# Decoder layer on one core: two-stage query projection, and energies and skip in one TensorE product of 192 columns

### Which function is being tuned?

```python
# 1: latent attention, 32 heads, latent of 4, q latent of 12
C_q  = ln(x) @ Wq_d + bq_d            # 512 -> 12
C_kv = ln(x) @ Wkv_d + bkv_d          # 512 -> 4
q = (C_q @ W_qk + b_qk).reshape(b, s, 32, 4)
attn = softmax(einsum('bqhd,bkd->bhqk', q, C_kv) / 2)
x = x + (attn @ (C_kv @ Wv_u + bv_u) per head) @ Wo + bo
# 2: cross attention over the sequence of 64 as channels; up = ln(x) is (b, 64, 512), down = ctx is (b, 64, 128)
q = Wq @ up;  k = Wk @ down;  v = Wv @ down;  skip = Wskip @ up
x = x + skip + softmax(q.T @ k / 8) @ v.T   (transposed back)
# 3: ffn
x = x + ln(x) @ W.T + bias + sum_n lora(n)
```

### What was edited?

The folded query weight and its preparation are gone. A first stage multiplies each 128-row chunk of the normed x with a padded 32-column weight (12 query latents, 4 key latents) into its own 32 partitions; ScalarE copies the 128 x 128 result out with the bias added; a second stage multiplies that with one 128 x 132 weight that holds four copies of W_qk and of an identity, so the four chunks are summed there. VectorE casts the first bf16 part from PSUM and makes the remainder; GpSimd keeps the other two parts. The skip weight scaled by the reciprocal deviation, plus identity, is now made on GpSimd as 64 columns beside the 128 columns of g, and the energies' product has 192 moving columns, its results in four PSUM banks instead of two; ScalarE copies the skip columns out to SBUF behind the exponentials, and the separate skip product is gone. The maximum of the energies is two reductions instead of one. To free banks, the phase-3 value sums and the transposed maxima move into the banks of `wide0`.

```diff
@@ sync
-            sp.dma_start(wqd[:], ...Wq_d...).then_inc(s["ld_wqd"], 16)
-            sp.dma_start(w13[0:QL, :], io["L0_attn_W_qk"]).then_inc(s["ld_qk"], 16)
...
+            sp.wait_ge(s["pads"], 1)
+            sp.dma_start(wlat[:, :, 0:QL], ...Wq_d...).then_inc(s["ld_lat"], 16)
+            sp.dma_start(wlat[:, :, QL:QL + LAT], ...Wkv_d...).then_inc(s["ld_lat"], 16)
+            for c in range(DC):
+                sp.dma_start(wqk[32 * c:32 * c + QL, :], io["L0_attn_W_qk"]).then_inc(s["ld_qk"], 16)
...
@@ gpsimd, p1_q
-                    nc.gpsimd.tensor_tensor(qr[:], qc[:], qcp[:, 0, :], ALU.subtract).then_inc(s["qr"], 1)
@@ gpsimd, p3_rstd (followed by p1_residual, which makes x0b)
                     nc.gpsimd.tensor_tensor(nmean2[:], mv2[u][:, 0:1], minus1[:], ALU.mult).then_inc(s["nmean2"], 1)
+                    if has(n, u, 1):
+                        pool.wait_ge(s["xa"], done(n, u, 1))
...
+                    nc.gpsimd.tensor_tensor(wr[:], ws2[:], rs2[u][:].broadcast_to([P, CD]), ALU.mult).then_inc(s["wr"], 1)
+                    pool.wait_ge(s["wr"], done(n, u))
+                    nc.gpsimd.tensor_tensor(gr[:, CM:CM + CD], wr[:], ident2[:], ALU.add).then_inc(s["rmat"], 1)
@@ scalar
-                def p1_q(n, u):
-                    act.wait_ge(s["qc"], done(n, u))
...
-                    nc.scalar.copy(qcp[:, 0, :], qc[:]).then_inc(s["qh"], 1)
+                def p1_lat(n, u):
...
+                    act.wait_ge(s["lat_ps"], done(n, u))
+                    if has(n, u, 1):
+                        act.wait_ge(s["qc_ps"], done(n, u, 1))
+                    nc.scalar.activation(lat[:], M[0][:, 0:P], ACT.Identity, bias=blat[:]).then_inc(s["lat"], 1)
...
+                def p4_skip(n, u):
+                    act.wait_ge(s["xa"], done(n, u))
+                    if has(n, u, 1):
+                        act.wait_ge(s["x2T"], done(n, u, 1))
+                    for k, half in enumerate((W[1], X)):
+                        ins = nc.scalar.copy(sk[:, 2 * k:2 * k + 2].rearrange("p c b m -> p b c m"), sets(half)[:, :, :, CM:SET])
+                    ins.then_inc(s["sk"], 1)
...
+                if n[1] is not None:
+                    p1_lat(n[1], 1 - r)
                 if n[4] is not None:
                     p4_gv(n[4], r)
                 if n[3] is not None:
                     p3_exp(n[3], 1 - r, 1)
@@ vector
-                    nc.vector.tensor_tensor(qc[:], M[0][:, 0:P + LAT], bqc[:], ALU.add).then_inc(s["qc"], 1)
+                    nc.vector.tensor_copy(qcp[:, 0, :], q_ps).then_inc(s["qh"], 1)
+                    nc.vector.tensor_copy(cf[:], M[0][:, 2 * P:2 * P + LAT])
...
+                    nc.vector.tensor_tensor(qr[:], q_ps, qcp[:, 0, :], ALU.subtract).then_inc(s["qr"], 1)
...
-                    nc.vector.tensor_reduce(mx1[:].rearrange("p b c -> p (b c)"), W[1][:].rearrange("p (c m) -> p c m", m=CM),
-                                            AX_X, ALU.max).then_inc(s["mx1"], 1)
-                def p4_rmat(n, u):
...
-                    nc.vector.scalar_tensor_tensor(rmat[:], wsbd[:], rs2[u][:], identf[:], ALU.mult, ALU.add).then_inc(s["rmat"], 1)
+                    for k, half in enumerate((W[1], X)):
+                        ins = nc.vector.tensor_reduce(mx1[:, :, 2 * k:2 * k + 2], sets(half)[:, :, :, 0:CM], AX_X, ALU.max)
+                    ins.then_inc(s["mx1"], 1)
@@ tensor
+                def p1_lat(n, u):
+                    pe.wait_ge(s["xnT"], done(n, u))
...
+                    for c in range(DC):
+                        ins = mm(M[0][32 * c:32 * c + 32, 0:P], wlat[:, c], xnT[:, c], start=True, stop=True)
+                    ins.then_inc(s["lat_ps"], 1)
                 def p1_qc(n, u):
-                    pe.wait_ge(s["xnT"], done(n, u))
-                    for c in range(DC):
-                        ins = mm(M[0][:, 0:P + LAT], xnT[:, c], wqc[:, c], start=(c == 0), stop=(c == DC - 1))
-                    ins.then_inc(s["qc_ps"], 1)
...
+                    pe.wait_ge(s["lat"], done(n, u))
+                    mm(M[0][:, P:2 * P + LAT], lat[:], wup[:], start=True, stop=True).then_inc(s["qc_ps"], 1)
@@ tensor, p4_energy (the wait on e0_1, the exponential that reads the same bank, stays)
                         pe.wait_ge(s["e0_1"], done(n, u, -1))
...
-                    pe.wait_ge(s["g"], done(n, u))
+                    pe.wait_ge(s["v"], done(n, u))
+                    pe.wait_ge(s["rmat"], done(n, u))
                     pe.wait_ge(s["x1c"], done(n, u))
...
-                            ins = mm(W[1][:, col:col + P], x1c[u][rows, c * P:(c + 1) * P], g[rows, :], start=True, stop=True)
+                            col = b * 512 + (c % 2) * SET
+                            ins = mm((W[1], X)[c // 2][:, col:col + SET], x1c[u][rows, c * P:(c + 1) * P], gr[rows, :],
+                                     start=True, stop=True)
...
-                def p4_skip(n, u):
...
-                    for c in range(DC):
-                        ins = mm(M[1][:, c * P:(c + 1) * P], x1c[u][:, c * P:(c + 1) * P], rmat[:], start=True, stop=True)
-                    ins.then_inc(s["skip"], 1)
```

More of the change, by code:

```diff
@@ L73, in decoder @@
         meanw = sb("meanw", [P, P])
[L74 to L80, removed]
+        wlat = sb("wlat", [P, DC, 32])
+        blat = sb("blat", [P, 1])
+        wqk = sb("wqk", [P, P])
+        wup = sb("wup", [P, P + LAT])
         wvu = sb("wvu", [LAT, D])
@@ L97, in decoder @@
         wvbd = sb("wvbd", [P, P])
-        wsbd = sb("wsbd", [P, P])
+        ws2 = sb("ws2", [P, CD])
+        ident2 = sb("ident2", [P, CD])
         fw = sb("fw", [P, DC, D])
@@ L119, in decoder @@
         xnT = sb("xnT", [P, DC, P])
-        qc = sb("qc", [P, P + LAT])
+        lat = sb("lat", [P, P])
+        cf = sb("cf", [P, LAT])
         qr = sb("qr", [P, P + LAT])
@@ L145, in decoder @@
         cin = two("cin", [P, CM])
-        g = sb("g", [P, CM])
+        gr = sb("gr", [P, CM + CD])
         v65 = two("v65", [P, 2, CD + 1])
@@ L151, in decoder @@
         pt = sb("pt", [P, 2, D])
-        rmat = sb("rmat", [P, P])
+        wr = sb("wr", [P, CD])
+        sk = sb("sk", [P, DC, 2, CD])
         rden1 = sb("rden1", [P, 2, DC])
@@ L167, in decoder, with sets @@
         W = [es.enter_context(nc.psum_tensor(f"wide{k}", [P, WIDE], F32)) for k in range(2)]
-        M = [es.enter_context(nc.psum_tensor(f"bank{k}", [P, 512], F32)) for k in range(4)]
-        names = """ld_wqd ld_qk ld_attn ld_vu ld_vo ld_x ld_ffn bq_one zeros halves masks1 masks2 identf ident w13p
-        wqdT_ps wqdT bqc_ps bqc wqc_ps wqc wvuT_ps wvuT xw_ps xw vbd mout_ps mout cvec_ps cvec
+        X = es.enter_context(nc.psum_tensor("pair", [P, WIDE], F32))
+        bank0, bank3 = [es.enter_context(nc.psum_tensor(f"bank{k}", [P, 512], F32)) for k in (0, 3)]
+        M = [bank0, X[:, 0:512], X[:, 512:1024], bank3]
+        SET = CM + CD
+        def sets(half):
+            return half[:].rearrange("p (b m) -> p b m", b=2)[:, :, 0:2 * SET].rearrange("p b (c m) -> p b c m", m=SET)
+        names = """ld_lat ld_qk ld_vu ld_vo ld_x ld_ffn pads blat_one zeros halves masks1 masks2 identf ident wup
+        wvuT_ps wvuT xw_ps xw vbd mout_ps mout cvec_ps cvec
         coef_ps coef lbT_ps lbT wT_ps wT wmean_ps wcen
-        st1 mv1 ve1 rs1 xn xT xnT x0b qc_ps qc qh qr qm ql cbd ctile qT qpart cstT cst
+        st1 mv1 ve1 rs1 xn xT xnT x0b lat_ps lat qc_ps qh qr qm ql cbd ctile qT qpart cstT cst
         a0_0 a0_1 mx0_0 mx0_1 mh0 mr0 mm0 ml0 mT0 mx0T b0_0 b0_1 e0_0 e0_1
         pv0 pvs pvT rden0 ctxn ctxTa ctxTb ctx_lo ctx_hi
-        o x1 st2 mv2 ve2 rs2 nmean2 x1c gv g v xa mx1 nmx1 ex_0 ex_1 pT e1 rmat skip pv1 rden1 pvn x2T
+        o x1 st2 mv2 ve2 rs2 nmean2 x1c gv g v xa mx1 nmx1 ex_0 ex_1 pT e1 wr rmat sk pv1 rden1 pvn x2T
         x2 st3 mv3 ve3 rs3 x2s ffn x2b y ffn_half y_half"""
@@ L336, in _ @@
         def _(pool):
-            nc.gpsimd.memset(bq13[:], 1.0).then_inc(s["bq_one"], 1)
+            nc.gpsimd.memset(blat[:], 0.0)
+            nc.gpsimd.memset(wqk[:], 0.0)
+            nc.gpsimd.memset(wup[:], 0.0)
+            nc.gpsimd.memset(wlat[:], 0.0).then_inc(s["pads"], 1)
             nc.gpsimd.memset(identf[:], 0.0)
@@ L352, in _ @@
             nc.gpsimd.tensor_copy(ident[:], identf[:]).then_inc(s["ident"], 1)
-            pool.wait_ge(s["ld_qk"], 32)
-            nc.gpsimd.tensor_copy(w13p[:].rearrange("c (j h) -> c j h", j=LAT),
-                                  w13[:].rearrange("c (h j) -> c j h", j=LAT)).then_inc(s["w13p"], 1)
+            nc.gpsimd.affine_select(out=blat[:], in_=blat[:], compare_op=ALU.not_equal, fill=1.0, base=-(QL + LAT),
+                                    pattern=[[-1, 1]], channel_multiplier=1).then_inc(s["blat_one"], 1)
+            for c in range(DC):
+                pool.wait_ge(s["pads"], 1 + c)
+                nc.gpsimd.affine_select(out=wup[:, P:P + LAT], in_=wup[:, P:P + LAT], compare_op=ALU.not_equal, fill=1.0,
```

(117 more changed lines are left out.)

47 lines of the change are left out of this document (18 added, 29 removed).

### What does the profiler show before the change?

One profiled execution on the slowest core, in us unless ns is written; L12 is line 12 of the kernel. 1 busy time (PEld: TensorE's weight loads), 2 busy tenths in 40 slices (PEclk: granted clock), 3 DMA queues, 4 the chain that ended last, 5 costly groups with the idle time before them and its releaser, 6 DMA issues.

```text
span 317.5 us, 7815 instructions
## 1 busy us (share of the span) xinstructions
PE 281.1 (89%) x2581; PEld 179.0 (56%) x2581; DVE 191.9 (60%) x388; ACT 152.5 (48%) x369; POOL 128.2 (40%) x342
## 2 busy tenths in 40 slices
PE   4597487687989999999999999999999999989785
PEld 3444264435657566666666665656565756555554
DVE  5204323547868586858686867676767666655533
ACT  2211133352646555656565646474747473645340
POOL 5302404240726362627272727272727272412122
PEclk9999589999999999999999999999999999999999
DMA  5961312021121313131322222222222212010000
GB/s 117 190 204 24 89 33 44 24 69 33 52 81 43 89 44 92 44 89 46 88 51 79 52 79 54 76 54 76 54 76 57 75 26 76 14 44 0 35 33 33
DMA packets 31401, 20.13 MB, mean 63 GB/s; under 512 B 22429, under 2 KB 24750, under 8 KB 31378
## 3 DMA queue, kind: packets, MB, share of 16 engines
q1 hardware_dynamic: 28770, 18.25, 22.1%
q10 hardware_dynamic: 2608, 1.58, 1.8%
HBM read 13.67 MB, written 6.16 MB: 62 GB/s over the span
## 4 chain that ended last, share of the span: by engine, by line
PE 43%; POOL 8%; issue 8%; DVE 8%; ACT 6%; ACTq 1%; POOLq 0%; DVEq 0%
PE bank L1180 17%; PE bank L1076 4%; PE bank L1107 4%; PE wide L1139 3%; ACT p L594 3%; DVE st L799 3%; DVE x L797 3%; PE bank L990 2%; PE bank L1083 2%; PE bank L1097 2%; POOL qr L399 2%; POOL qcp L403 2%; POOL qcp L401 2%; POOL ctile L408 1%; PE wide L1189 1%
## 5 line engine op out<-in xcount | busy, mean ns | idle before, releaser
L1180 PE MATMUL bank<-weff,x2T 128*128 128x512 f32 x120 | 60.9, 612 | 0.8 <-ACT x2s L647 0.8
L761 DVE TENSOR_REDUCE mx<-wide 128x16 f32<-128x1024 f32 x32 | 39.2, 1224 | 18.9 <-PE wide L1029 18.4
L375 POOL TENSOR_TENSOR ve<-mv,epsc 128x1 f32<-128x1 f32 x32 | 6.1, 191 | 95.5 <-DVE mv L804 95.5
L594 ACT ACTIVATE p<-wide,zero 128x1024 f32<-128x1024 f32 x32 | 35.8, 1120 | 13.1 <-PE wide L1058 13.1
L622 ACT ACTIVATE ex<-wide,nmx 128x128 f32<-128x128 f32 x128 | 34.5, 376 | 1.8 <-POOL nmx L452 1.8
L1180 PEld LDWEIGHTS bank<-weff,x2T 128*128 128x128 f32 x120 | 19.6, 191 | 21.1 <-issue 19.9
L632 ACT ACTIVATE x1c<-x,nmean 128x512 f32<-128x512 f32 x16 | 11.6, 723 | 39.7 <-POOL nmean L445 39.7
L391 POOL TENSOR_TENSOR x0b<-xin,cvec 128x512 f32<-128x512 f32 x16 | 20.3, 1271 | 13.6 <-DVE cvec L714 13.6
L797 DVE TENSOR_TENSOR x<-bank,x0b 128x512 f32<-128x512 f32 x16 | 11.1, 692 | 23.5 <-PE bank L1107 23.5
L465 POOL TENSOR_TENSOR x2b<-x2s,fbias 128x512 f32<-128x512 f32 x16 | 20.4, 1276 | 8.2 <-ACT x2s L647 8.2
L789 DVE COPY pvs<-bank 128x512 f32<-128x512 f32 x16 | 11.1, 691 | 19.6 <-PE bank L1076 19.6
(11 more groups left out here) (148 smaller groups left out, 560.5 us busy)
## 6 DMA issues: line engine op xcount, KB each, us to landing
qst<-q_scr SPq DMA_DIRECT2D x96, 48.0 KB
out_y<-y SPq DMA_DIRECT2D x15, 256.0 KB, 2.0
xin<-in_x SPq DMA_DIRECT2D x14, 256.0 KB, 2.6
q_scr<-qpart SPq DMA_DIRECT2D x16, 96.0 KB, 2.0
wo<-in_L_attn_Wo SPq DMA_DIRECT2D x1, 1024.0 KB, 7.2
fw<-in_L_ffn_W SPq DMA_DIRECT2D x1, 1024.0 KB
cin<-in_ctx ACTq DMA_DIRECT2D x16, 64.0 KB, 2.2
xin<-in_x ACTq DMA_DIRECT2D x2, 256.0 KB, 2.9
```

Of the source, the lines that this page charges most:

```text
L594: nc.scalar.activation(p0[:, cols], W[k][:], ACT.Exp, bias=zero[:], scale=float(LAT) ** -0.5).then_inc(s[f"e0_{k}"], 1)
L761: nc.vector.tensor_reduce(mx0[u][:, :, half], W[k][:].rearrange("p (b h c) -> p b h c", b=2, c=S), AX_X, ALU.max)\
L1180: ins = mm(M[3][:, 0:D], x2T[u][:, c, :], weff[:, c], start=(c == 0), stop=(c == DC - 1))
```

### How long did it take before?

| what | before |
|---|---|
| time, median of 3 (lowest to highest) | 320.47 us (319.64 to 320.66) |
| profiled execution: time / span in the trace | 319.6 us / 317.5 us |
| TensorE matmuls, busy | 281.1 us, 89% |
| TensorE weight loads, busy | 179.0 us, 56% |
| VectorE, busy | 191.9 us, 60% |
| ScalarE, busy | 152.5 us, 48% |
| GpSimd, busy | 128.2 us, 40% |
| chain that ended last: TensorE / GpSimd / VectorE / ScalarE / issue | 43 / 8 / 8 / 6 / 8% |
| mean granted TensorE clock | 0.984 of full speed |

### What was predicted before the run?

A dependence loop through the other engines was taken to bound each step: 7.8 us plus an unchanged 7.92, against 15.84 before. About eleven full steps gave plus or minus 2 us, with start delays besides: 321 us expected, range 314 to 327.

### Faster or slower?

The kernel now needs 8.1% more time.

| what | before | after |
|---|---|---|
| time, median (lowest to highest) | 320.29 us (319.64 to 320.66) | 346.32 us (344.84 to 347.09) |
| ratio, 95% interval | | 1.0809 (1.0764 to 1.0855) |
| profiled execution: time / span | 319.6 / 317.5 us | 345.69 / 343.6 us |
| TensorE matmuls busy | 281.1 us, 89% | 282.0 us, 82% |
| mean granted TensorE clock | 0.984 | 0.930 |

The account below looks back on a forecast made before the run.

Parts of the forecast that it names:

- Hardly any of the work taken away reaches the end: Steady step: about 1.4 us less TensorE busy time, hardly shortening the kernel, because a dependence loop lasts the whole step.
- the forecast 15.7: Steady step between adds of x1: 7.8 us to the ffn's start plus 7.92 us unchanged, against 15.84 us before.
- Idle time costs nothing: TensorE ahead of the energies' wait: skip product (1.16 us) and saved query time just turn into idle time.
- the sum: Add of x1 to ffn's start: 5.3 us, energies 1.4, scores 0.6, transposes 0.5; 7.8 us against 7.92.
- a delay of the next load: GpSimd: two operations ahead of the residual delay the next input; no size given.
- The weight loads delay the start by 1 us: Kernel start: three more weight loads on one queue delay it by perhaps 1 us.
- The sizes of the products: TensorE, each step: query product from 1.07 to 0.6 us; energies from 1.16 to likely 1.4, at most 1.7.
- The way to a shorter time: Steady steps: exponential not delayed, GpSimd's part held most steps; each gains 0.5 us, 314 us total; faster had chance 0.35.

### Why was the prediction wrong?

The main cause: the change took work from TensorE that stood ahead of waits for other engines, so TensorE went idle there, and after that idling its granted clock fell to 0.50 (1.2 GHz) in stretches; and one VectorE add (x2T, the transposed residual), one of whose operands moved from PSUM to SBUF, was held up by a GpSimd operation (x0b, the next input plus a constant vector). Together they took the kernel from 320.29 to 346.32 us. Useless products in the idle places, nothing else, brought it to 336.16 us; with GpSimd's operation moved as well, and eight useless instructions a step instead of twelve, it took 328.64 us, and with two edits that keep the clock up at the start 321.41 us.

- **Hardly any of the work taken away reaches the end: right, in part by luck.** The prediction said that a loop of dependences through the other engines is as long as the step: 7.8 us from the add of x1 to the ffn's start, by way of ScalarE's exponential, and 7.92 us from there to the next add. TensorE's idle time from 115 to 275 us grew from 2.8 to 16.1 us. The second part was right, 7.92 us; in the steady part the whole miss lies in the first, which took 8.22 us in a step whose clock held (148.18 to 156.40 us) and 9.85 us in one whose clock fell (180.95 to 190.80 us). With useless products and x0b moved it took 7.91 us (178.49 to 186.40 us) and a step 15.92 us on average, near the forecast 15.7. But the chain there is another one: not the exponential, but GpSimd's x0b (1.25 us), which now stands ahead of the centred x1, and ScalarE's latents.
- **Idle time costs nothing: the step that failed.** The prediction turned the time of the skip and query products into idle time and put it into the sum at zero. In one step of the changed kernel TensorE was busy 2.52 us of 4 (waits of 0.63, 0.24 and 0.61 us), and for the next 3 us the clock was 0.50; the energies then took about 2.8 instead of 1.5 us, the scores behind them 0.98 instead of 0.60. A step with such a fall takes 17.8 to 17.9 us, one without 16.1 to 16.2 (one, with a wait for a transfer, 16.6). About 1.8 us of useless products a step, which nobody reads, took the kernel from 346.32 to 336.16 us and the clock of the steady part from 0.95 to 1.00. The clock fell though no single wait in the steady part was above 1.0 us. The Trainium skill, TensorE: Matmul & The Clock Gate, What's actually happening, says that the throttled state is the default and that activity releases it. That activity holds the clock up, the useless products bear out; that the throttled state is the default, no row here shows (the profile gives 1.00 for the first 2 us, in which TensorE had not yet begun).
- **A cost that the sum did not have: x2T.** The diff shows that this add now reads two SBUF tiles, and the two GpSimd operations that it puts ahead of x0b push x0b into the same time; the prediction saw the second only as a delay of the next load. The add took 1.38 us (median) instead of 0.69 and ended 0.54 us after x0b each time. With x0b moved away it took 0.69 us with the same operands. Before, the two overlapped by 0.29 us, x0b from 159.44 to 160.71 us and the add from 160.42 us, and the add, with one operand in PSUM, took 0.69 us. The Trainium skill, SBUF — State Buffer, SBUF: two separate sides, states the rule: VectorE and GpSimd share a pair of ports as an exclusive lock, a VectorE operation with two SBUF inputs takes part when GpSimd's reads SBUF, and whichever starts first has it for its whole instruction. The trace agrees: x0b keeps its 1.27 us, the add pays. Where the clock holds, this costs about 0.4 us a step: with useless products in both kernels and a clock of 1.00 in the steady part, a step takes 16.33 us with x0b where the change put it and 15.92 us with x0b moved.
- **Moving x0b alone does not remove the loss.** With x0b moved and nothing else, the kernel took 342.74 to 346.38 us in three executions and 331.88 us in a fourth. In the one with a trace TensorE kept waiting for the maximum (6.2 us from 115 to 275 us) and for ScalarE's latents (4.3 us), and the clock kept falling, in five of ten steps. With the useless products too, it took 328.64 us.
- **The weight loads delay the start by 1 us: wrong in sign.** The first add of x1 came at 57.12 us instead of 58.92. The start lost time behind it: the clock was 0.73 from 57 to 82 us (1.00 before), where the eight products for the mean of the ffn weight took 5.30 us instead of 3.65. The useless products one step earlier and the centring in two halves brought that clock to 1.00 and 328.64 to 321.41 us; which of the two did more stays open.
- **The sizes of the products were about right.** The two query stages take about 0.8 us (0.6 forecast), the energies of 192 columns 1.5 us at full clock (1.4 forecast).
- **The way to a shorter time was half right, a way to a much longer one was missing.** The prediction gave 314 us as its strongest way to the other side: that GpSimd's bf16 parts held most steps, so that each gains 0.5 us. The query half alone, with the old energies and skip, took 316.27 us and 15.31 us a step, 0.35 less than before. In the kernel before the chain of a step runs through GpSimd's bf16 parts (162.20 to 164.24 us); with the query half alone it goes from the exponential to the energies, the scores, the transposes and the ffn without them. A way to a longer time than a slightly longer chain was not looked for.

What stays open: what decides in which steps the clock falls. Useless products in the idle places removed every fall from the steady part, so the idle places are needed for it, but they are not enough. In the full change TensorE was idle for 16.1 of 160 us and the clock fell in five of ten steps; steps with the same waits held it. With x0b moved alone TensorE was idle for 11.7 us, and the clock fell in five of ten steps as well. With the copied skip alone it was idle for 15.1 us, and the clock held throughout the steady part of the trace. In that kernel TensorE waits at two places of a step, for the maximum and for x2T; with both halves there is a third between them, for the latents. That this is what matters was not tried.

### What carries over to other kernels?

Before work is taken from an engine at 89%, look up what it will wait for next; if it is TensorE and the answer is another engine, count what its clock does after the gap, and test it by putting useless products into the gap: if the kernel gets faster, the clock is part of the loss. When an operand of a VectorE operation moves from PSUM to SBUF, look which GpSimd operation runs beside it. Run the halves of a double change apart: here one was worth 1.2% and the pair cost 8.1%.

### What did the runs show of the hardware that was not expected?

- The granted clock fell to 0.50, and stayed there for the next 3 us of work, after 4 us in which TensorE had worked 2.52 us between waits of 0.24 to 0.63 us. In another step of the same execution the same 2.52 of 4 us were followed by 3 us at 1.00.
- The changed kernel with one GpSimd operation, x0b, moved alone took between 331.88 and 346.38 us, at mean clocks of 0.953 to 0.906; with the useless products as well, four runs lay within 0.92 us of each other.
- An add of two SBUF operands waits for a GpSimd operation that began earlier, for up to 0.8 us; the same add with one operand in PSUM took 0.69 us although the two overlapped by 0.29 us.
